# A LoRA'd feed-forward block: the A matrix of each sample's adapter gathered from a DRAM table

### Which function is being tuned?

```python
conv = conv_general_dilated(x, weight, padding=[(4, 4)], feature_group_count=4)
y = conv + (cond_128 @ c_weight.T)[:, :, None] + bias[None, :, None]
seg = searchsorted(starts, arange(32), side='right') - 1
adapter_idx = clip(seg - 1, 0, 2)
A, Bw = lora_A[adapter_idx], lora_B[adapter_idx]       # 16x2048 and 2048x16 per sample
lo = einsum('bsr,bor->bso', einsum('bsd,brd->bsr', y, A), Bw)
out = x + y @ W.T + ffn_bias + where((seg > 0)[:, None, None], lo, 0)
```

### Which lines change?

A table of four rows of blocks (the three adapters' A, scaled and split into high and low fp16 parts, and a block of zeros) is written to DRAM once. GpSimd gathers each sample's block into `a_sel`, and TensorE multiplies y with that block alone; where a product holds the sum of two samples' terms, with two blocks. VectorE's `stack` no longer masks; it sums over the parts and scales. New: the row numbers `row_a` on VectorE, and the semaphores. The `a_sel` buffer first holds the table's blocks. The core of the diff:

```diff
-        a_sp = sb("a_sp", [P, KT + KH, 2, AR], F16)
+        a_sel = sb("a_sel", [P, GSIZE, KT + KH, 2, RANK], F16)
...
-        def t_ps(pr, r):
-            return mix_ps[:, pr, 2 * AR * r:2 * AR * (r + 1)]
+        def t_ps(pr, i):
+            at, w = {1: (0, 1), 0: (32, 2), 2: (96, 1), 4: (128, 1)}[i]
+            return mix_ps[:, pr, at:at + 2 * RANK * w].rearrange("p (w s r) -> p w s r", w=w, s=2)
...
+            sp.wait_ge(al_ready, 1)
+            sp.wait_ge(a_zero, 1)
+            sp.dma_start(at_d.rearrange("(a p) c -> p a c", p=P), a_sel[:].rearrange("p a k s r -> p a (k s r)")).then_inc(
+                s_atable, 16)
...
+            def gather_a(n, b):
+                nc.gpsimd.indirect_dma_start(a_sel[:, b].rearrange("p k s r -> p (k s r)"), None, at_d,
+                                             bass.IndirectOffsetOnAxis(row_a[:, n:n + 1], 0)).then_inc(s_asel[b], 16)
...
             pool.wait_ge(tt_ready, 2)
             for s in (2, 3):
                 gather_b(sample(0, s), 0, s)
+            pool.wait_ge(rowa_ready, 1)
+            pool.wait_ge(s_atable, 16)
+            for s in range(GSIZE):
+                gather_a(sample(0, s), s)
             for s in (0, 1):
                 pool.wait_ge(out_done, 4 + 2 * s + 2)
                 gather_b(sample(0, s), 0, s)
...
                 for pr in range(2):
+                    if t - pr == 10 and 2 * pr < members(G + 1):
+                        pool.wait_ge(t_done, after_t(G, 1, pr))
+                        for s in (2 * pr, 2 * pr + 1):
+                            gather_a(sample(G + 1, s), s)
...
-            def stack(source_ps, mask, q, bias, to, seen):
-
-                sel = t_sel[:, 0:q]
-                nc.vector.tensor_tensor(sel, source_ps.rearrange("p (q a r) -> p q a r", q=q, a=ADAPTERS),
-                                        mask.unsqueeze(1).to_broadcast([P, q, ADAPTERS, RANK]),
-                                        ALU.mult).then_inc(t_seen, 1)
+            def stack(source_ps, mask, bias, to, seen):
+
+                if mask is None:
+                    nc.vector.tensor_reduce(t_f[:, 1], source_ps.rearrange("p (q r) -> p r q", r=RANK), AX.X,
+                                            ALU.add).then_inc(t_seen, 1)
...
+            dve.wait_ge(row_ready, 1)
+            link(nc.vector.scalar_tensor_tensor(row_f[:], lmask[:, 0, :], 3.0, lmask[:, 2, :], ALU.mult, ALU.add))
...
+            link(nc.vector.scalar_tensor_tensor(row_f[:], lmask[:, 1, :], 2.0, row_f[:], ALU.mult, ALU.add))
...
+            link(nc.vector.tensor_scalar(row_f[:], row_f[:], -1.0, 3.0, ALU.mult, ALU.add))
...
+            link(nc.vector.tensor_scalar(row_f[:], row_f[:], float(P), pack[:, IOTA_O:IOTA_O + 1], ALU.mult, ALU.add))
...
+            nc.vector.tensor_copy(row_a[:], row_f[:]).then_inc(rowa_ready, 1)
...
-            def a_of(i, k):
-                return {0: k, 1: KH + k, 2: KH + k, 4: KT + k}[i]
+            def a_of(pr, i, k):
+                ws, at = {0: ((0, 2), k), 1: ((0, 1), KH + k), 2: ((1, 2), KH + k), 4: ((1, 2), KT + k)}[i]
+                return a_sel[:, 2 * pr + ws[0]:2 * pr + ws[1], at]
...
                 if with_t and i == 0:
-                    pe.wait_ge(al_ready, 1)
+                    for s in range(2):
+                        pe.wait_ge(s_asel[2 * pr + s], 16 * (G + 1))
...
                     if with_t:
-                        a = a_of(i, k)
-                        nc.tensor.matmul(t_ps(pr, region), yh, a_sp[:, a].rearrange("p s r -> p (s r)"),
-                                         start=(k == 0), stop=False)
+                        nc.tensor.matmul(t_ps(pr, i), yh, a_of(pr, i, k), start=(k == 0), stop=False)
...
                     if with_t:
-                        ins = nc.tensor.matmul(t_ps(pr, region)[:, 0:AR], yl, a_sp[:, a, 0], start=False,
+                        ins = nc.tensor.matmul(t_ps(pr, i)[:, :, 0], yl, a_of(pr, i, k)[:, :, 0], start=False,
                                                stop=(k == KH - 1))
```

More of the change, by code:

```diff
@@ L141, in x_max_at, with build @@
     return None
-def build(nc, xq_d, xr_d, wq_d, g_d, pack_d, la_d, lb_d, starts_d, bscr_d, wsc_d, tb_d, out_d):
+def build(nc, xq_d, xr_d, wq_d, g_d, pack_d, la_d, lb_d, starts_d, bscr_d, wsc_d, tb_d, at_d, out_d):
     from contextlib import ExitStack
@@ L170, in build @@
         ctxb = sb("ctxb", [P, GROUPS, N], F32)
-        t_sel = sb("t_sel", [P, 6, ADAPTERS, RANK], F32)
+        t_sel = sb("t_sel", [P, ADAPTERS, RANK], F32)
         t_f = sb("t_f", [P, 2, RANK], F32)
         lmask = sb("lmask", [P, ADAPTERS, N], F32)
-        lmask_a = sb("lmask_a", [P, ADAPTERS, N], F32)
         row_f = sb("row_f", [P, N], F32)
         row_no = sb("row_no", [P, N], U32)
+        row_a = sb("row_a", [P, N], U32)
         starts = sb("starts", [P, STARTS], I32)
@@ L216, in build @@
         pack = y32[:, 3072:3072 + PACK]
-        a_raw = y32[:, 3840:3840 + (KT + KH) * AR]
+        a_raw = y32[:, 3840:3840 + (KT + KH) * AR].rearrange("p (k a r) -> p k a r", k=KT + KH, a=ADAPTERS)
         lcmp = y32[:, 4992:4992 + 6 * N].rearrange("p (k n) -> p k n", k=6)
@@ L275, in build @@
         s_table = sem("s_table")
+        s_atable = sem("s_atable")
+        s_asel = [sem(f"s_asel{b}") for b in range(GSIZE)]
         s_bsel = [sem(f"s_bsel{b}") for b in range(GSIZE)]
@@ L297, in build @@
         row_ready = sem("row_ready")
+        rowa_ready = sem("rowa_ready")
+        a_zero = sem("a_zero")
         eye_ready = sem("eye_ready")
@@ L587, in _ @@
             nc.gpsimd.memset(t_stack[:], 0.0).then_inc(pool_init, 1)
+            nc.gpsimd.memset(a_sel[:, ADAPTERS], 0.0).then_inc(a_zero, 1)
             def all_max(out, src, at):
@@ L683, in _ @@
             act.dma_start(starts[:], starts_d).then_inc(s_starts, 16)
-            act.dma_start(a_raw[:, 0:KT * AR], la_d).then_inc(s_araw, 16)
+            act.dma_start(y32[:, 3840:3840 + KT * AR], la_d).then_inc(s_araw, 16)
             act.dma_start(b_raw, lb_d).then_inc(s_braw, 16)
@@ L805, in _ @@
             act.wait_ge(as_ready, 1)
-            nc.scalar.activation(a_sp[:, :, 0, :], a_raw.rearrange("p (k r) -> p k r", r=AR), ACT.Identity,
-                                 scale=scl[:, AX_:AX_ + 1]).then_inc(ah_ready, 1)
+            for a in range(ADAPTERS):
+                ins = nc.scalar.activation(a_sel[:, a, :, 0], a_raw[:, :, a], ACT.Identity, scale=scl[:, AX_:AX_ + 1])
+            ins.then_inc(ah_ready, 1)
             bound_w(5)
@@ L1034, in y_sum @@
                 ins.then_inc(op_sum[pr], 1)
-            def stack(source_ps, mask, q, bias, to, seen):
-                sel = t_sel[:, 0:q]
-                nc.vector.tensor_tensor(sel, source_ps.rearrange("p (q a r) -> p q a r", q=q, a=ADAPTERS),
-                                        mask.unsqueeze(1).to_broadcast([P, q, ADAPTERS, RANK]),
-                                        ALU.mult).then_inc(t_seen, 1)
+            def stack(source_ps, mask, bias, to, seen):
+                if mask is None:
+                    nc.vector.tensor_reduce(t_f[:, 1], source_ps.rearrange("p (q r) -> p r q", r=RANK), AX.X,
+                                            ALU.add).then_inc(t_seen, 1)
+                else:
+                    nc.vector.tensor_tensor(t_sel[:], source_ps.rearrange("p (a r) -> p a r", a=ADAPTERS),
+                                            mask.to_broadcast([P, ADAPTERS, RANK]), ALU.mult).then_inc(t_seen, 1)
                 if bias is None:
@@ L1046, in stack @@
                 dve.wait_ge(t_seen, seen)
-                link(nc.vector.tensor_reduce(t_f[:, 0], sel.rearrange("p q a r -> p r (q a)"), AX.X, ALU.add))
+                if mask is None:
+                    link(nc.vector.tensor_scalar(t_f[:, 0], t_f[:, 1], inv[:, AX_:AX_ + 1], None, ALU.mult))
+                else:
+                    link(nc.vector.tensor_reduce(t_f[:, 0], t_sel[:].rearrange("p a r -> p r a"), AX.X, ALU.add))
                 settle()
@@ L1064, in stack_first @@
                     dve.wait_ge(ts_ready, s)
-                stack(t_ps(s, 1)[:, 0:AR], lmask[:, :, s:s + 1], 1, None, t_stack[:, s], s + 1)
+                stack(mix_ps[:, s, 0:AR], lmask[:, :, s:s + 1], None, t_stack[:, s], s + 1)
             def stack_t(G, w, pr):
@@ L1075, in stack_t @@
                     dve.wait_ge(tt_done, after_t(G - 1, 1, pr) if G > 0 else pr + 1)
-                stack(mix_ps[:, pr, 2 * AR * w:2 * AR * (2 * w + 2)], lmask_a[:, :, n:n + 1], 2 * w + 4, scl[:, c:c + 1],
-                      t_stack[:, pr], after_t(G, w, pr))
+                stack(mix_ps[:, pr, 64 * w:64 + 96 * w], None, scl[:, c:c + 1], t_stack[:, pr], after_t(G, w, pr))
             DEST = [T11, T11, T12, T22, T22, T12, T21]
@@ L1205, in _ @@
             dve.wait_ge(s_araw, 16)
-            nc.vector.tensor_reduce(pmax[:, AX_:AX_ + 1], a_raw[:, 0:KT * AR], AX.X, ALU.max,
+            nc.vector.tensor_reduce(pmax[:, AX_:AX_ + 1], y32[:, 3840:3840 + KT * AR], AX.X, ALU.max,
```

(30 more changed lines are left out.)

### What did one profiled run look like?

How to read it: one execution, slowest core, us unless ns; L and a number is a source line. 1 busy time by engine, 2 the same in 40 slices (tenths; PEclk the granted TensorE clock), 3 DMA queues, 4 the chain that set the end, 5 groups by cost and what they waited for, 6 DMA issues and landing times.

```text
span 1533.0 us, 20401 instructions
## 1 busy us (share of the span) xinstructions
PE 1485.1 (97%) x8011; PEld 775.2 (51%) x8011; DVE 1131.5 (74%) x1744; ACT 498.9 (33%) x627; POOL 122.6 (8%) x140
## 2 busy tenths in 40 slices
PE   6999987999999999999999999999999999999997
PEld 5446633544555545555455555555455555544443
DVE  7877798876977887778877887778877887752221
ACT  3665633233333342233322333233232333220000
POOL 1510020000100000010100000010100001010000
PEclk9999998999999999999999999999999999999999
DMA  9996686675766767577766867577766867667797
GB/s 380 330 375 230 225 308 238 231 274 208 268 227 250 277 234 281 213 263 279 261 240 230 294 225 275 210 272 264 260 240 232 302 229 273 220 240 259 274 387 294
DMA packets 82718, 405.21 MB, mean 264 GB/s; under 512 B 9120, under 2 KB 9120, under 8 KB 62144
## 3 DMA queue, kind: packets, MB, share of 16 engines
q1 hardware_dynamic: 75616, 383.18, 68.4%
q0 software_dynamic: 6432, 19.57, 4.1%
q10 hardware_dynamic: 576, 1.16, 0.2%
HBM read 338.79 MB, written 65.09 MB: 263 GB/s over the span
## 4 chain that ended last, share of the span: by engine, by line
PE 80%; DVE 5%; DMA 2%; issue 1%; ACT 0%; DVEq 0%; ACTq 0%
PE out_ps L1520 22%; PE out_ps L1511 22%; PE out_ps L1513 22%; PE conv_ps L1436 9%; PE out_ps L1453 2%; DMA ring<-w_blocks_scratch 2%; PE mix_ps L1509 1%; DVE ops L1012 1%; PE mix_ps L1516 1%; DVE ops L963 0%; DVE ops L984 0%; DVE front L1142 0%; DVE front L1145 0%; DVE front L1144 0%; DVE tiles L1089 0%
## 5 line engine op out<-in xcount | busy, mean ns | idle before, releaser
L1511 PE MATMUL out_ps<-ring,ops 128*128 128x512 f16 x1680 | 637.5, 379 | 4.6 <-DMA ring<-w_blocks_scratch 4.6
L1513 PE MATMUL out_ps<-ring,ops 128*128 128x512 f16 x1680 | 637.8, 380 | 0.0
L1520 PE MATMUL out_ps<-ring,ops 128*128 128x512 f16 x1680 | 636.6, 379 | 0.0
L1089 DVE SCALAR_TENSOR_TENSOR tiles<-out_ps,oinv,tiles 128x512 f32<-128x512 f32 x210 | 157.2, 749 | 227.1 <-PE out_ps L1453 115.1
L1520 PEld LDWEIGHTS out_ps<-ring,ops 128*128 128x128 f16 x1680 | 164.7, 98 | 199.3 <-issue 1.9
L1511 PEld LDWEIGHTS out_ps<-ring,ops 128*128 128x128 f16 x1680 | 163.7, 97 | 192.2 <-issue 6.5
L1513 PEld LDWEIGHTS out_ps<-ring,ops 128*128 128x128 f16 x1680 | 163.9, 98 | 131.6
L781 ACT ACTIVATE cv<-conv_ps,es 128x512 f32<-128x512 f32 x104 | 71.5, 687 | 488.0 <-PE conv_ps L1436 488.0
L1436 PE MATMUL conv_ps<-front,g_sp 128*128 128x256 f16 x1248 | 155.7, 275 | 13.0 <-DVE front L1153 13.0
L792 ACT ACTIVATE front<-front,scl 128x1024 f16<-128x1024 f32 x104 | 113.7, 1141 | 157.4 <-DVE front L1145 157.4
L764 ACT ACTIVATE ops<-y,scl 128x1024 f16<-128x1024 f32 x105 | 116.4, 1139 | 120.6 <-PE out_ps L1453 51.9
(11 more groups left out here) (149 smaller groups left out, 1219.6 us busy)
## 6 DMA issues: line engine op xcount, KB each, us to landing
ring<-w_blocks_scratch SPq DMA_DIRECT2D x111, 2048.0 KB, 8.7
tiles<-in_xr SPq DMA_DIRECT2D x124, 256.0 KB, 6.7
out<-tiles SPq DMA_DIRECT2D x124, 256.0 KB, 5.7
xq<-in_xq SPq DMA_DIRECT2D x29, 1026.5 KB, 5.2
w_blocks_scratch<-ops SPq DMA_DIRECT2D x16, 1024.0 KB, 6.3
ring<-in_wq SPq DMA_DIRECT2D x12, 1024.0 KB, 14.5
w_blocks_scratch<-ops SPq DMA_DIRECT2D x16, 768.0 KB, 5.0
y<-in_xq SPq DMA_DIRECT2D x2, 1026.5 KB, 8.0
```

The lines of the kernel that those rows point to most:

```text
L1089: nc.vector.scalar_tensor_tensor(tile, out_ps[:, bank(G, p, i, pr), :], oinv[:, pair_no(G, pr), p:p + 1], tile, ALU.mult, ALU.add).then_in ...
L1511: nc.tensor.matmul(out_ps[:, bk, :], yh, w_ring[:, b % RING, k, 0], start=(fresh and k == 0), stop=False, skip_group_check=True)
L1513: nc.tensor.matmul(out_ps[:, bk, :], yh, w_ring[:, b % RING, k, 1], start=False, stop=False, skip_group_check=True)
L1520: ins = nc.tensor.matmul(out_ps[:, bk, :], yl, w_ring[:, b % RING, k, 0], start=False, stop=(k == KH - 1), skip_group_check=True)
```

### How fast was the old version?

| what | value |
|---|---|
| time, median of 3 runs | 1533.2 us (1533.13 to 1536.45) |
| profiled execution: its own time, its span | 1534.84 us, 1533.0 us |
| TensorE matmul (PE) busy | 1485.1 us, 97% |
| VectorE (DVE), ScalarE (ACT), GpSimd (POOL) busy | 1131.5, 498.9, 122.6 us |
| granted TensorE clock, mean | 0.992 of full |
| DMA | 405.21 MB, 264 GB/s |
| small LoRA matmuls, 96 and 48 columns | 480 of each, mean 204 and 187 ns |

### What was predicted before the run?

The prediction took TensorE to bound the kernel where the change acts: 1533.2 us, less 6.9 us for narrower matmuls, plus 11.7 us lost mainly to the first group's late start, gives 1538 us, range 1529 to 1544.

### What happened to the run time?

Slower: a run takes 0.64% more time than it did.

| | before | changed |
|---|---|---|
| time, median of 5 runs each, us | 1533.2 (1530.98 to 1537.58) | 1544.35 (1543.51 to 1548.12) |
| ratio | | 1.0064 (the two medians alone give 1.0073), 95% interval 1.0044 to 1.0084: slower |
| profiled execution's own time, span, us | 1534.84, 1533.0 | 1546.16, 1544.2 |
| granted TensorE clock, mean | 0.992 | 0.982 |
| GpSimd busy, us | 122.6 | 157.2 |

TensorE's steps did become shorter.

A forecast was written before the change was run, and what follows sets the result against it.

The forecast's parts named there:

- TensorE bounds the kernel, so a shorter step counts in full: Where the change acts, TensorE is 97% busy without gaps between matmuls; a whole step of four takes 0.715 us.
- A least time per small matmul limits the gain to about 6.9 us: Each step's two small LoRA matmuls fall from about 0.068 to 0.054 us: 0.014 us less, times 480.
- In proportion to columns: Strongest way to end not slower: no least time, the small pair shrinks with its columns, 16.9 us gained, 1528 us.
- From the second group on the extra gathers are early enough: After the first group, GpSimd's extra gathers, 1.1 us each, delay nothing.
- The first product starts near 236 us, as a gather lands 4.7 us after its issue: Group 0: gathers of A issue at 228.94 and 231.20 us; convolution starts near 254 us, 17 us late.
- Six of these microseconds come back: Of the first group's 17 us delay, some 6 us return: slow matmuls and some 4 us of later short waits go.
- Up to 1 us for VectorE's added arithmetic: VectorE's added row arithmetic costs up to 1 us.
- The sum, +4.8 us: Whole kernel: 6.9 us gained by narrower matmuls against about 11.7 us lost, 1533.2 to 1538.0 us.
- the size of the loss: First group: 17 us late, some 6 us coming back, up to 1 us of VectorE arithmetic; about 11.7 us lost.

### Why the forecast held in direction and was too small

The forecast was 1538 us, in a range of 1529 to 1544 us; the measured 1544.35 us lies 0.35 us above that range. The main cause of the slowdown is that the first product of group 0 now waits for the gathers of A, which stand in GpSimd's in-order program behind two tensor operations on y and two gathers of B: it began at 238.28 instead of 211.22 us. With the four gathers moved ahead of that work, to 117 us, and nothing else changed, the kernel took 1527.3 us against 1535.31 us before, 0.5% faster; the kernel before, with only a similar hold added to its first product, took 1552.68 us.

- *TensorE bounds the kernel, so a shorter step counts in full.* Right: from group to group the changed kernel gains 1.04 us per 64 steps, 16 ns per step.
- *A least time per small matmul limits the gain to about 6.9 us.* Right: 7.6 us by the step times (0.715 us before, 0.7010 and 0.6986 after); with the four gathers moved ahead the end of the work came 7.6 us sooner. In proportion to columns it would have been 16.9 us. Three wide matmuls take three times 0.2157 us (the mean distance of their starts in the changed kernel), so the two small ones take 0.6986 less 0.6471 us, 26 ns each in the mean, at 32 and 16 columns, and 27 ns at 64 and 32. The Trainium skill states in "TensorE: Matmul & The Clock Gate", Part 1, that the distance of two starts never falls below about 25 ns however few the columns; the trace agrees.
- *From the second group on the extra gathers are early enough.* Right: no later matmul on A waited for a gather.
- *The first product starts near 236 us, as a gather lands 4.7 us after its issue.* It was 238.28 us. GpSimd's gathers came at the forecast places, 0.8 us earlier than those of B there before, but from issue to first product it took 7.9 us. The 4.7 us were the median of five gathers between 200 and 300 us; the two at exactly these places had taken 8.2 and 9.2 us already in the kernel before. The mechanism was right, and this term too small. The first convolution came 19.3 us late instead of 17.
- *Six of these microseconds come back: the slow matmuls after the wait before the convolution, and some 4 us of later short waits.* The size is right, in part by luck. The distance was 19.3 us at the first convolution and 13.24 us some 50 us later, so 6.0 us came back, and the 13.24 us remained. But TensorE's waiting in this stretch fell only from 3.07 to 1.53 us, 1.5 us instead of 4. Some 0.7 us is the shorter steps. The rest, some 3.8 us, fits the low clock: the kernel before ran slow from 237.43 to 241.57 us and again from 255.01 to 258.73 us, the changed kernel not at all between its first convolution and 338 us.
- *Up to 1 us for VectorE's added arithmetic.* Not seen: what GpSimd does on VectorE's result at 209.46 us before came at 208.64 us after. In the kernel with the gathers moved ahead, which has the same arithmetic, it came at 211.22 us; a cost of 1 us cannot be told from such a spread.
- *The sum, +4.8 us.* The profiled runs differ by 11.2 us. The step that failed is the size of the loss, 11.7 us in the forecast. At the 300 us mark it is about 2.4 us larger than forecast (13.24 measured against 10.8, which is 11.7 less about 0.9 us gained by then). The largest part is the later landing: 3.2 us more than the 4.7 us, of which the earlier issue made up 0.8. And 4.7 us were not in the sum at all: 2.9 us at 338 us, where TensorE waited 2.98 us as before but then ran at 1.2 GHz until 344.05 us, and 1.8 us in the tail, where after a wait of 2.40 us for a block of W its wide matmuls stood 0.42 us apart until 1508 us, in windows at a granted clock down to 0.76.

These 4.7 us are probably in part chance. The same wait of 2.97 to 2.98 us left the clock high in the kernel before, in the one with the gathers moved ahead and in the one with the held product, and so did waits of 1.89, 1.97 and 2.62 us for W in their tails. Of the five runs of the changed kernel three have spans of 1541.6 to 1542.4 us at a mean clock of 0.985, the two others 1544.2 and 1546.2 us at 0.982. A fall more or less would fit the difference between the profiled run and the three; that is not shown, since only the profiled run has a trace. What decides whether such a wait lowers the clock was not tested and stays open.

### What carries over to other kernels?

A gather that feeds the first matmul of a stage belongs where its inputs are ready, not where the code of its stage begins: an in-order engine delays it by all that stands before it, and here moving four gathers turned 0.6% slower into 0.5% faster. Before counting on narrower matmuls, look how far the narrow ones already stand apart in the timeline; from 64 and 32 columns to 32 and 16 only 2.4 ns of a 0.7 us step were left to win here. A transfer's landing time is better read at the very place it will have than from a median over a longer stretch: here 8.2 and 9.2 us against 4.7 us. When the bounding engine loses time once at a start, take the distance of equal instructions in both traces along the span: a constant distance is a start-up loss, a growing one a running cost.

### What was not expected of the hardware?

Waits of nearly equal length had different effects on the clock: after 2.97 to 2.98 us of idle TensorE went on at 2.4 GHz in three traces and fell to 1.2 GHz in one, at a price of 2.9 us. Yet the shorter wait some 40 us later, 2.59 to 2.60 us, was followed by slow matmuls in all four. A gather's landing was no constant: the median for the gathers of A was 7.3 us at the start of group 0 and 3.6 us between 1000 and 1200 us in the same kernel, for the same bytes. The busy share of the DMA engines was 1.02 between 232 and 236 us and 0.68 to 0.77 in the later stretch; that this made the difference was not tested.
